# Causal attention inside a three-layer kernel: second score term on 128 rows, 512 queries per key block in the transposed part

## The diff under test

- A tensor `k_low` holds k's low part on all 128 rows. The second term of the scores multiplies `q_parts` by `k_low` (128 rows) in place of `q_row` by `k_one` (64 rows); the product of the two low parts is thereby added. `k_one` is filled from `k_low` by ScalarE at the start of the batch (by VectorE once, at the end of the scan stage).
- VectorE makes k's low part before it copies q's high part into `q_row`, and it splits q and k before it takes outputs 2 and 3.
- Transposed scores, exponential and values run in 12 blocks of 128 keys by up to 512 queries (8 of 512, 4 of 256), in place of 10 blocks of 256 by 256. The mask is added between the two terms.
- The output is copied from PSUM twice a batch (512 queries), in place of four times.
- The order of the batch changes with it on all engines, and the last batch's second norm is taken whole, no longer in two parts.

```diff
 def split_k():                                   # scan stage
-    nc.vector.tensor_tensor(a.k_one[0:C, :], ps_w[0:C, :], a.k_high[0:C, :].bitcast(F32),
+    nc.vector.tensor_tensor(a.k_low[:, :], ps_w[:, :], a.k_high[:, :].bitcast(F32),
                             ALU.subtract).then_inc(k_ready, 1)
+    dve.wait_ge(k_ready, 1)
+    nc.vector.tensor_copy(a.k_one[0:C, :], a.k_low[0:C, :].bitcast(F32)).then_inc(k_ready, 1)
...
-        blocks = [(d, g) for d in range(SPANS) for g in range(d + 1)]
+        HALVES = L // H
+        blocks = [(half, kt) for half in range(HALVES) for kt in range((half + 1) * H // 128)]
+        ENDS = [n + 1 for n, (half, kt) in enumerate(blocks) if kt == (half + 1) * H // 128 - 1]
+        def window(n):
+            half, kt = blocks[n]
+            return max(SPAN * (kt // 2), H * half), H * (half + 1)
...
 def scores(b, d):
...
     nc.tensor.matmul(out[:, 0:n], q_parts[:, queries], k_high[:, at:at + n], start=True, stop=False)
-    mm = nc.tensor.matmul(out[:, 0:n], q_row[0:C, queries], k_one[0:C, at:at + n], start=False, stop=not last)
+    mm = nc.tensor.matmul(out[:, 0:n], q_parts[:, queries], k_low[:, at:at + n], start=False, stop=not last)
...
+def scores_t(b, n):
+    half, kt = blocks[n]
+    lo, hi = window(n)
+    if kt == 0:
+        pe.wait_ge(row_ready, SPANS * b + 2 * (half + 1))
+        if half == 0:
+            at_least(pe, row_kept, b)
+            at_least(pe, one_ready, b)
     at_least(pe, probs_ready, BLOCKS_T * b + n - 1)
+    keys, out = slice(128 * kt, 128 * (kt + 1)), ps_t[n % 2][:, 0:hi - lo]
+    nc.tensor.matmul(out, k_high[:, keys], q_parts[:, lo:hi], start=True, stop=False)
+    if lo == SPAN * (kt // 2):
+        nc.tensor.matmul(out[:, 0:SPAN], a.ident_bf[:, :], a.mask_t[:, kt % 2, :, :].rearrange("p a b -> p (a b)"),
+                         start=False, stop=False)
+    nc.tensor.matmul(out, k_one[0:C + 2, keys], q_row[0:C + 2, lo:hi], start=False, stop=True).then_inc(st_ready, 1)
+def attend(b, n):
+    half, kt = blocks[n]
+    lo, hi = window(n)
+    pe.wait_ge(probs_ready, BLOCKS_T * b + n + 1)
...
+    nc.tensor.matmul(ps_o[0:C + 1, lo - H * half:], v_one[:, kt, :], probs[n % 2][:, 0:hi - lo],
+                     start=(kt == 0), stop=True, skip_group_check=True).then_inc(pv_done, 1)
...
 def batch(b, first=False, last=False):           # TensorE
     scores(b, 0)
     scores(b, 1)
+    maxima(b, 0)
     if not last:
         tokens(b + 1)
     scores(b, 2)
+    maxima(b, 1)
+    scores_t(b, 0)
+    scores_t(b, 1)
     scores(b, 3)
+    attend(b, 0)
+    maxima(b, 2)
+    scores_t(b, 2)
+    attend(b, 1)
+    scores_t(b, 3)
+    attend(b, 2)
+    maxima(b, 3)
+    attend(b, 3)
+    scores_t(b, 4)
+    scores_t(b, 5)
+    turn_back(b, 0)
+    for n in range(4, BLOCKS_T):
+        attend(b, n)
+        if n + 2 < BLOCKS_T:
+            scores_t(b, n + 2)
+        if n == 5:
+            turn_back(b, 1)
+        if not last:
+            if n in (6, 8):
+                normed(b + 1, (n - 6) // 2)
+            if n == BLOCKS_T - 2:
+                project(b + 1)
+    turn_back(b, 2)
     if not last:
         values(b + 1)
+    turn_back(b, 3)
...
+def keep_low(b):                                 # ScalarE, at the start of a batch
+    act.wait_ge(k_ready, b)
+    nc.scalar.activation(k_one[0:C, :], k_low[0:C, :].bitcast(F32), ACT.Copy).then_inc(one_ready, 1)
+def take_output(b, half):
+    act.wait_ge(pv_done, BLOCKS_T * b + ENDS[half])
+    at_least(act, back_psum, SPANS * b + 2 * half)
+    nc.scalar.activation(o_t[:, :], ps_o[0:C + 1, :], ACT.Copy).then_inc(ot_ready, 1)
...
 def split_qk(b):                                 # VectorE
...
-    nc.vector.tensor_copy(q_row[0:C, :], q_parts[0:C, :].bitcast(F32)).then_inc(q_ready, 1)
     dve.wait_ge(k_high_ready, b)
-    nc.vector.tensor_tensor(k_one[0:C, :].rearrange("p (h n) -> p h n", h=2), ps_s[0:C, 2:4, :],
+    nc.vector.tensor_tensor(k_low[:, :].rearrange("p (h n) -> p h n", h=2), ps_s[:, 2:4, :],
...
                             ALU.subtract).then_inc(k_ready, 1)
+    nc.vector.tensor_copy(q_row[0:C, :], q_parts[0:C, :].bitcast(F32)).then_inc(row_kept, 1)
...
 def batch(b, first=False, last=False):           # VectorE
     maximum(b, 0)
+    maximum(b, 1)
     if not first:
         center_x2(b - 1)
-    maximum(b, 1)
     maximum(b, 2)
     maximum(b, 3)
-    output(b, 0)
...
     else:
         norm_x2(b - 1)
+    output(b, 0)
     if not last:
         norm_x(b + 1)
     output(b, 1)
+    if not last:
+        split_qk(b + 1)
     output(b, 2)
-    if last:
-        center_x2(b, 3, 0, EARLY)
-    else:
-        split_qk(b + 1)
     output(b, 3)
     if not last:
         take_values(b + 1)
...
-norm_x2(B - 1, 3, 0, EARLY)
-center_x2(B - 1, 4, EARLY, TILES)
-norm_x2(B - 1, 4, EARLY, TILES)
+center_x2(B - 1)
+norm_x2(B - 1)
```

More of the change, by code:

```diff
@@ L94, in attention_tensors @@
     a.k_one = sb("k_one", [128, L], F32R)
+    a.k_low = sb("k_low", [128, L], F32R)
     a.v_one = sb("v_one", [128, TILES, C + 1])
@@ L913, in attention_stage @@
         ident, tok, small = a.ident, a.tok, a.small
-        q_parts, k_high, q_row, k_one, v_one = a.q_parts, a.k_high, a.q_row, a.k_one, a.v_one
+        q_parts, k_high, q_row, k_one, k_low, v_one = a.q_parts, a.k_high, a.q_row, a.k_one, a.k_low, a.v_one
         xs = sb("xs", [C, L])
@@ L923, in attention_stage @@
         xn_t = sb("xn_t", [C, L])
-        probs = [sb(f"probs_{i}", [128, 2 * SPAN]) for i in range(2)]
+        probs = [sb(f"probs_{i}", [128, H]) for i in range(2)]
         max_parts = sb("max_parts", [128, TILES, 2])
@@ L928, in attention_stage @@
         neg_max = sb("neg_max", [128, TILES, C + 2], F32R)
-        o_t = sb("o_t", [C + 1, SPAN])
+        o_t = sb("o_t", [C + 1, H])
         inv = sb("inv", [128, 2, 1])
@@ L944, in attention_stage @@
             inv_ready back_done tok_res_ready ln2_step ln2_rstd u_ready u_high_ready u_low_ready x2_ready
-            u_all_ready zeroed passed"""
+            u_all_ready zeroed passed row_kept one_ready"""
         (xs_ready, tok_psum, tok_ready, ln_step, ln_rstd, xn_ready, xnt_psum, xnt_ready, q_psum,
@@ L949, in attention_stage @@
          ot_ready, back_psum, inv_ready, back_done, tok_res_ready, ln2_step, ln2_rstd, u_ready, u_high_ready,
-         u_low_ready, x2_ready, u_all_ready, zeroed, passed,
+         u_low_ready, x2_ready, u_all_ready, zeroed, passed, row_kept, one_ready,
          ) = [sem(name) for name in names.split()]
@@ L958, in attention_stage @@
         pieces = [(i, at, min(H, width(i) - at)) for i in range(TILES) for at in range(0, width(i), H)]
-        blocks = [(d, g) for d in range(SPANS) for g in range(d + 1)]
+        HALVES = L // H
+        blocks = [(half, kt) for half in range(HALVES) for kt in range((half + 1) * H // 128)]
         PIECES, BLOCKS_T = len(pieces), len(blocks)
-        EARLY = TILES - 2
+        ENDS = [n + 1 for n, (half, kt) in enumerate(blocks) if kt == (half + 1) * H // 128 - 1]
+        def window(n):
+            half, kt = blocks[n]
+            return max(SPAN * (kt // 2), H * half), H * (half + 1)
         def halves(t):
@@ L1007, in _ @@
                 rstd2(2)
-                rstd2(3, 0, EARLY)
-                rstd2(4, EARLY, TILES)
+                rstd2(3)
             @block.tensor
@@ L1054, in scores @@
                     if d == 0:
-                        at_least(pe, q_ready, 2 * b)
+                        at_least(pe, q_ready, b)
                         at_least(pe, k_ready, b)
@@ L1069, in scores, with maxima @@
                         mm.then_inc(scores_ready, 1)
-                def maxima(b, d, back):
+                def maxima(b, d):
                     pe.wait_ge(max_ready, SPANS * b + d + 1)
-                    at_least(pe, back_done, SPANS * b + back)
+                    at_least(pe, back_done, SPANS * b)
                     at_least(pe, row_ready, SPANS * b + d)
@@ L1079, in maxima @@
                     mm.then_inc(row_psum, 1)
[L1081 to L1085, removed]
-                    at_least(pe, probs_ready, BLOCKS_T * b + n - 1)
[L1087 to L1096, removed]
@@ L1098, in attend @@
-                def attend(b, d, g):
-                    n = blocks.index((d, g))
+                def scores_t(b, n):
[6 more added lines that the diff above has]
+                            at_least(pe, one_ready, b)
+                    at_least(pe, probs_ready, BLOCKS_T * b + n - 1)
+                    keys, out = slice(128 * kt, 128 * (kt + 1)), ps_t[n % 2][:, 0:hi - lo]
[4 more added lines that the diff above has]
+                    nc.tensor.matmul(out, k_one[0:C + 2, keys], q_row[0:C + 2, lo:hi], start=False, stop=True).then_inc(st_ready, 1)
@@ L1101, in attend @@
+                def attend(b, n):
+                    half, kt = blocks[n]
+                    lo, hi = window(n)
                     pe.wait_ge(probs_ready, BLOCKS_T * b + n + 1)
-                    if g == 0:
```

(67 more changed lines are left out.)

## The program it belongs to

```python
t = _to_tokens(x)                       # (4, 1024, 64)
t = t + attn(_ln_t(t), Wq, Wk, Wv)
t = t + ffn(_ln_t(t), ...)

def attn(x, Wq, Wk, Wv):
    q = jnp.einsum('btc,hc->bth', x, Wq)
    k = jnp.einsum('btc,hc->bth', x, Wk)
    v = jnp.einsum('btc,hc->bth', x, Wv)
    scores = jnp.einsum('bth,bsh->bts', q, k) * 64 ** (-0.5)
    scores = jnp.where(causal, scores, -jnp.inf)
    return jnp.einsum('bts,bsh->bth', jax.nn.softmax(scores, axis=-1), v)
```

## Where the time went without the edit

| | before |
|---|---|
| median of three runs | 1088.44 us |
| lowest, highest | 1081.15, 1089.23 us |
| time of the profiled execution | 1078.87 us |
| its span in the profile | 1077.0 us |
| busy PE / PEld | 924.0 (86%) / 562.8 us (52%) |
| busy DVE / ACT / POOL | 664.4 (62%) / 408.8 (38%) / 543.6 us (50%) |
| mean granted TensorE clock | 0.907 |

### One profiled run, no edit

One profiled execution on the slowest core, in us unless ns is written; L12 is line 12 of the kernel. 1 busy time (PEld: TensorE's weight loads), 2 busy tenths in 40 slices (PEclk: granted clock), 3 DMA queues, 4 the chain that ended last, 5 costly groups with the idle time before them and its releaser, 6 DMA issues. The chain is left out here.

```text
span 1077.0 us, 10674 instructions
## 1 busy us (share of the span) xinstructions
PE 924.0 (86%) x3402; PEld 562.8 (52%) x3402; DVE 664.4 (62%) x742; ACT 408.8 (38%) x563; POOL 543.6 (50%) x363
## 2 busy tenths in 40 slices
PE   5668888878788778966698989797999999999997
PEld 2223333323233223322245555467888888888886
DVE  0798998999999999999735547552322222322322
ACT  4445564646474655543024232231222222222221
POOL 3567887878888788756403094923112212213110
PEclk8879998989999899988868587788999999999998
DMA  8677897879788888866195300000112111121110
GB/s 191 219 263 251 303 307 281 297 246 306 268 310 273 265 296 279 314 216 216 43 117 57 84 1 0 0 1 1 40 40 78 39 53 65 39 71 46 39 39 39
DMA packets 66274, 161.36 MB, mean 150 GB/s; under 512 B 23635, under 2 KB 24165, under 8 KB 66229
## 3 DMA queue, kind: packets, MB, share of 16 engines
q1 hardware_dynamic: 66244, 161.01, 46.9%
HBM read 158.73 MB, written 2.26 MB: 149 GB/s over the span
## 5 line engine op out<-in xcount | busy, mean ns | idle before, releaser
L425 POOL TENSOR_TENSOR prod<-hidden,c_wide 128x1024 f32<-128x1024 f32 x128 | 306.3, 2405 | 113.5 <-PE ps_y L513 75.2
L513 PE MATMUL ps_y<-prod,ident 128*128 128x512 f32 x512 | 262.5, 648 | 74.1 <-POOL prod L425 74.0
L816 DVE TENSOR_TENSOR_SCAN hidden<-decay,ps_d 128x1024 f32<-128x1024 f32 x99 | 226.4, 2287 | 13.0 <-DVE ps_d L802 1.9
L513 PEld LDWEIGHTS ps_y<-prod,ident 128*128 128x128 f32 x512 | 100.2, 205 | 229.0 <-POOL prod L425 116.8
L1712 PE MATMUL ps_conv<-hankel,u_high 128*128 128x512 f32 (+1 forms) x768 | 214.3, 360 | 0.0
L1712 PEld LDWEIGHTS ps_conv<-hankel,u_high 128*128 128x128 f32 x768 | 138.3, 189 | 24.4
L1712 PE MATMUL ps_conv<-hankel,u_low 128*128 128x512 f32 (+1 forms) x384 | 138.0, 359 | 0.0
L1582 POOL CAST block_mix<-even 64x256 fp32r (+1 forms) x32 | 12.6, 394 | 230.6 <-PE ps_head L1692 229.5
L802 DVE TENSOR_TENSOR ps_d<-ps_x,b_wide 128x1024 f32<-128x1024 f32 x99 | 121.2, 1225 | 6.1 <-ACT dtx L681 2.0
L1839 DVE TENSOR_TENSOR k_high<-ps_conv,q_parts 128x256 fp32r<-128x256 f32 x32 | 13.6, 425 | 126.4 <-ACT tail L1812 74.2
L1839 DVE TENSOR_TENSOR k_one<-ps_conv,q_row 128x256 fp32r<-128x256 f32 x32 | 13.6, 425 | 115.1 <-ACT tail L1812 63.2
(11 more groups left out here) (269 smaller groups left out, 1424.2 us busy)
## 6 DMA issues: line engine op xcount, KB each, us to landing
b_wide<-bc_rows SPq DMA_DIRECT2D x128, 512.0 KB, 5.3
c_wide<-bc_rows SPq DMA_DIRECT2D x128, 512.0 KB, 4.9
hankel<-filters SPq DMA_DIRECT2D x16, 1026.0 KB, 5.2
plus<-in_M_phi_plus SPq DMA_DIRECT2D x2, 1024.0 KB, 11.0
minus<-in_M_phi_minus SPq DMA_DIRECT2D x2, 1024.0 KB, 16.3
x_pair<-in_x SPq DMA_DIRECT2D x2, 768.0 KB, 8.5
bc_rows<-dt_low SPq DMA_DIRECT2D x8, 128.0 KB, 4.6
out<-plus SPq DMA_DIRECT2D x2, 512.0 KB, 3.1
```

Source lines behind the costliest of these rows:

```text
L425: nc.gpsimd.tensor_tensor(prod[k % PAIR][:, :], hidden[k % DEEP][:, :], c_wide[s % BC_DEEP][:, :], ALU.mult).then_inc(prod_ready, 1)
L513: mm = nc.tensor.matmul(out, ident[:, :], halves(prod[k % PAIR])[h], start=False, stop=(s == N - 1))
L816: nc.vector.tensor_tensor_scan(hidden[k % DEEP][:, order], left[:, order], right[:, order], 0.0, ALU.mult, ALU.add).then_inc(hidden_ready, 1)
```

## Expected

Attention was taken as paced by TensorE, its scores at 1.2 GHz with exposed weight loads. The terms -18 - 5 - 3 + 4 + 3 + 1 summed to -18 us, giving 1070 us, range 1057 to 1081.

## Timing with the edit

The edit saved 2.6% of the run time.

| | before | after |
|---|---|---|
| median | 1084.8 us (4 runs, 1080.3 to 1089.23) | 1055.88 us (4 runs, 1054.69 to 1057.51) |
| time of the profiled execution | 1078.87 us | 1056.61 us |
| span in the profile | 1077.0 us | 1054.5 us |
| busy PE / PEld | 924.0 / 562.8 us | 892.4 / 538.3 us |
| mean granted TensorE clock | 0.907 | 0.920 |

The kernel is faster: the ratio of the times is 0.9735, 95% interval 0.9681 to 0.9788. Ratios leave out runs in a slower state (of all runs here one, of the kernel before, at 1088.56 us), so they are not quite the quotients of the medians. The two profiled executions lie 22.3 us apart. Nearly all of that is in attention, which lies between 545 and 733 us of the profile before, and not only between 570 and 715.

A forecast was written before the change was run, and what follows sets the result against it.

The forecast's parts named there:

- the clock: TensorE's clock in attention: a shorter gap might also keep it up and give more; no size in the sum.
- the starting value: The median given for the kernel before, 1088.44 us, from which the sum of -18 us was taken.
- the hidden loads: Scores in attention: second-term loads on 128 rows run under the matmul ahead; 28.8 us at most, about -18 us counted.
- The third taken off: Scores: a third of the 28.8 us is lost again, as some loads were hidden already and VectorE's maxima are close behind.
- the boundary between batches: Between batches: q_row's copy (1.95 us) leaves the path to k's low part; about -5 of 5.4 us waited.
- the wait for the normed tokens (xn): Attention: VectorE centres the next tokens without first waiting for an output; about 3 of PE's 7.6 us wait go.
- blocks of 512 queries: Transposed scores, exponentials and values: columns stay the same, instructions get longer, loads there were hidden; counted as nothing.
- Steps against it: First transposed block waits for the second row copy, +4; last batch's norm and late outputs, +3; scan-stage copy, +1 us.

## Afterwards

### Why the prediction was right in its direction and cause, and wrong in its size

The forecast was 1070 us, range 1057 to 1081; measured are 1055.88 us, 1.1 us below the range. Two things made the forecast too high. The step that failed is the clock: the sum carried it at nothing, and the runs price it at some 7 to 12 us. The larger part of the distance is the starting value, 1088.44 us, a high one for the kernel before.

**The main cause.** The kernel is faster because the second score term no longer changes the row count between one matmul and the next. In the kernel before, the term ran on 64 rows between matmuls on 128, and its weight load (0.28 us at 1.2 GHz), like that of the mask (0.11), began only when the matmul ahead had all but ended:

```profile
601.01 0.58 PE L1064 MATMUL ps_s<-k_high,q_parts 128*128 128x256 f32 x1
...
601.51 0.28 PEld L1065 LDWEIGHTS ps_s<-k_one,q_row 64*128 64x128 f32 x1 [0.22 <-issue]
601.52 0.58 PE L1065 MATMUL ps_s<-k_one,q_row 64*128 64x256 f32 x1
602.02 0.11 PEld L1067 LDWEIGHTS ps_s<-mask,ident_bf 128*128 128x128 bf16 x1 [0.22 <-issue]
...
602.08 0.78 PE L1064 MATMUL ps_s<-k_high,q_parts 128*128 128x512 f32 x1
```

Such a piece took 1.07 us; with 128 rows in the second term its loads run under the matmul ahead and it took 0.67 us. With this part alone put on the kernel before, it took 1056.18 us, and with this part alone taken out of the kernel after, 1087.57 us. Even 66 rows are enough: 1057.52 us. With both terms on 64 rows the loads between them were hidden too (1.3 us idle), and only those next to matmuls on more rows waited (1075.0 us): what counts is the change of rows. The Trainium skill, in "TensorE: Matmul & The Clock Gate", section "Step-by-step: what each phase is for", says that a load is pulled ahead of running matmuls when the row groups don't conflict or when it goes to the background buffer. The traces agree that loads are pulled ahead between matmuls on the same rows (0.67 us for a piece), and show that one crossing between 64 and 128 rows is not. The section "The mechanism" of the same page of the Trainium skill says that loads overlap only where the row groups differ; the loads at 128 after 128 rows and at 64 after 64 overlap here, so the measurement decides against that sentence for this case.

**Step: the hidden loads, said to give 18 us.** The mechanism was right. The 28.8 us that the step started from are the time of all loads in the scores, and not all were open. Counted one by one in the trace of the kernel before, as loads that start within the last 0.08 us of the matmul ahead, open were all 48 of the second term (12.3 us), 18 of 48 of the first (4.7) and all 32 of the mask (3.3): 20.2 us. In the kernel after 0.8 us are left, so the loads themselves gave 19.4 us. The forecast had the scores of each batch at 1.2 GHz; 14 of the 48 second terms ran at 2.4 GHz, where the load takes 0.18 us. The third taken off was meant to hold the maxima too. PE's wait for them grew from 2.2 us to 6.8 with the 128 rows alone and to 12.2 in the whole change. Net of that, -18 was too much and not too little; it came near by luck, as the clock made up for it.

**Step: the clock, named but given no price.** This is the term that failed. "A shorter gap might also keep the clock up" stood beside the sum, and the gap between batches was not what did it: with VectorE's copy of q put back ahead of k's low part the gap was longer, and the time at 1.2 GHz 58 us, less than the 67 of the changed kernel. With the loads exposed, the granted clock stayed at 1.2 GHz for longer. In the first batch before, PE ran its scores, transposed scores and values without an idle gap in the profile, and the clock was at 0.50 from 553 to 568 us; in the kernel after it stayed at 1.00 from 549 to 573 us. Kernel before (window, PE, PEld, DVE, ACT, POOL, clock):

```profile
553.00:568.00 15.00, 15.00 (x42) 8.60 (x42) 5.92 (x16) 2.33 (x5) 0.00 (x0) 0.50 1.39 158
```

Kernel after:

```profile
549.00:573.00 24.00, 22.08 (x96) 11.77 (x95) 13.52 (x39) 9.16 (x20) 8.28 (x5) 1.00 1.39 156
```

A row of PE that reads 15.00 of 15.00 hid the exposed loads, as the row of a matmul whose load is exposed begins with that load. Over attention, the time at 1.2 GHz was 94 us before, 67 us after, 63 us in the kernel before with 128 rows alone, and 116 us in the kernel after with 64 rows. Its price is an estimate, as no run held the clock still. Attention became 21.1 us shorter, although PE waited 6.0 us more for other engines (31.7 us in all, 25.7 before); with 19.4 us from the loads, 7.7 us are left over. The same sum leaves 6.6 us for the kernel before with 128 rows alone (21.8 + 4.1 - 19.3) and 11.8 us for the kernel after with 64 rows (27.7 + 5.2 - 21.1). The spread of one kernel's runs says the same from another side: the kernel before took 1067.9 us in a run with a mean granted clock of 0.917 and 1085.0 us in one with 0.900. At equal clock it lay 10 us above a kernel with hidden loads (1067.9 and 1058.3 us, both at 0.917) and 16 us in another pair (1077.7 and 1061.7 us, both at 0.911), of 24 and 22 us between the medians, so that 14 and 6 us went with the clock.

What keeps the clock down is less sure than the loads. "What's actually happening" on the same page of the Trainium skill says that the gate follows how busy the PE has recently been. By the rows of PE the two stretches above do not show it: 15.00 of 15.00 us at 0.50, 22.08 of 24.00 at 1.00. The order of the four kernels fits their open loads (20.2 and 21.9 us open at 94 and 116 us, 0.8 and 0.9 us open at 67 and 63). But with both terms on 64 rows 11.1 us of loads lay open, half of the 21.9 with the second term alone on 64 rows, and the time at 1.2 GHz was 107 us, not far from its 116. So the clock does not follow the exposed load time alone, and the rest is open.

**The starting value.** The sum was taken from the median given, 1088.44 us. In all its runs the kernel before lay between 1067.9 and 1089.2 us, with medians of 1079.9 and 1078.9 us in later runs, while the changed one stays within 3 us. The profile the sum was read from was itself of 1078.87 us. So of the 14 us between 1070 and 1055.88, the starting value accounts for 9.6 (1088.44 - 1078.87) and the terms for some 4: -18 was said, and the two profiled executions lie 22.3 us apart.

**Step: the boundary between batches, said to give 5 us.** Right in kind. PE's wait for k's low part fell from 5.4 to 1.0 us, and putting VectorE's copy of q back in front of it costs 3.8 us.

**Step: the wait for the normed tokens (xn), said to give 3 us, and the maxima.** The wait for xn, 7.6 us, is gone altogether, more than I said. But PE now waits 12.2 us for the maxima in place of 2.2; with the 128 rows alone it was 6.8, so about half of the growth comes with the hidden loads and half with the new order. The longest of these waits, 5.6 us in the third batch, ends with the first maximum after VectorE's centring of the batch before, which ran there from 629.4 to 636.8 us; PE has three banks for score pieces and had filled them. I had seen that VectorE was close and lumped it into the third taken off the loads. Putting the centring back ahead of the second span changed nothing (1057.23 us): PE runs ahead of VectorE in either order, and waits 11.8 us.

**Step: blocks of 512 queries, counted as nothing.** The kernel before with 128 rows alone and the kernel after differ by 0.3 us, so blocks, outputs and order come to nothing together. As the place of the copy of q, one part of the order, is worth 3.8 us, the other parts together cost about as much. They were not run apart, so that the blocks themselves are worth nothing is not shown.

**Steps against it, said to cost 8 us.** The first transposed block of a batch now waits for ScalarE's second copy of maxima into q_row. This wait rose from 0.5 to 1.9 us in all, +1.4 and not +4. From the start of the last copy of an output to the expert stage it takes 10.1 us (699.56 to 709.66) against 6.4 (726.16 to 732.55), +3.7 where +3 was said. PE's waits for outputs over the whole of attention, of which the sum had only those at the end, went from 2.2 to 6.4 us. The extra copy of k's low part at the end of the scan stage, +1, can't be told from the scatter of that stage: attention began between 543.4 and 546.5 us in the eight traces.

### What to carry to other kernels

Where a matmul on few rows stands between matmuls on many, look in the timeline at when its weight load starts: if it waits for the end of the matmul ahead, widen the operand (with data that may be added; 66 rows were enough in place of 64) before anything else is reordered. Price the clock too when TensorE's loads get hidden, and read the granted clock by batch for it, not PE's busy share; and ask whether the starting value is a typical run. When two waits on one engine are shortened, look for what that engine must still do in the same stretch: here PE no longer waits 7.6 us for xn, and waits 10 us more for the maxima.

### What the runs showed of the hardware

- A weight load of 128 columns in fp32r at 1.2 GHz ran under the matmul ahead when both had 128 rows, both 64, or 128 and 66 in turn (idle 0.5 to 1.3 us over 48 loads), and waited for its end between 128 and 64 rows (18.2 us idle behind "issue" over 48 loads).
- At 1.2 GHz the mask's load in bf16 took 0.15 us hidden and 0.10 us exposed; the fp32r load 0.33 us hidden and 0.28 us exposed. A hidden load's row is the longer one.
- The clock was at 0.50 with PE shown busy for 15.00 of 15.00 us, and stayed at 1.00 in a stretch where it was busy for 22.08 of 24.00.
- One unchanged kernel took 1067.9 us in a run with a mean granted clock of 0.917 and 1085.0 us in one with 0.900.
